# Maxima copied in two halves, each waited for by its own score product, and the second layer's first down product moved behind q and v

## The chip, the cores and the metric

The kernel runs on one core of a Trainium2 chip. The metric is the device time of one execution in microseconds, lower is better. A measurement is a median of several executions; the profile is of one more.

## What is computed

Two transformer layers over 64 batch elements of 256 tokens with 256 channels and 16 heads of 16 channels. Layer 0 is pre-norm: causal self attention ("sa"), cross attention to 120 context tokens ("ca"), a ReLU feed-forward of width 1024. Layer 1 is cross attention only, with a normalised context and a mask, then a GELU feed-forward. Cut to what matters:

```python
h = layer_norm(x, ln1_g, ln1_b)
x = x + mha(h, h, h, ..., causal=True)            # layer 0, "sa"
h = layer_norm(x, ln2_g, ln2_b)
x = x + mha(h, encoder_output, encoder_output, ..., causal=False)   # "ca"
h = layer_norm(x, ln3_g, ln3_b)
x = x + relu(h @ ffn_w1 + ffn_b1) @ ffn_w2 + ffn_b2
...                                                # layer 1
q = (layer_norm(x) @ q_w); k, v = layer_norm(context) @ kv_w
attn = softmax(where(mask, neg, q k^T * scale)); x = x + (attn @ v) @ proj_w + proj_b
x = x + gelu(layer_norm(x) @ fc1_w + fc1_b) @ fc2_w + fc2_b
```

## The kernel before

Each layer is a loop over 32 turns, and a turn works on two batch elements, one in each of two slots. The work of an element is a list of steps (`("k", "ca")`, `("max", "ca", 1, 2)`, `("down", 0)` and so on), and the list is cut in two, `phase1` and `phase2`. While one slot does phase 2 (next element's norms and projections, feed-forward), the other does phase 1 (attention). `merge` interleaves the two lists by the numbers of `RUNS`: so many steps of phase 2, so many of phase 1, and so on. Every engine walks the same merged list in order and does its own share of each step, so RUNS sets the order on TensorE, VectorE, ScalarE and the DMA queue alike. In what follows "A" is the slot in phase 2 and "B" the one in phase 1.

Matmul inputs are split into a high and a low part (`_hi`, `_lo`): ScalarE copies the high part out of PSUM, VectorE subtracts it to get the low part, and the product step takes 12 matmuls. The `q` and `k` products are split in the same way and then laid out by head with DMAs from SyncE's queue: six for k (line 548), then three each for the two halves of q (line 536). The next max step waits for k and for the first half of q.

Attention: the step `max` computes scores into PSUM on TensorE, and VectorE reduces each tile to negated row maxima `neg` (line 823). The step `c` transposes the maxima (line 1007), and ScalarE copies them into eight extra rows of the query tile `qs` (line 638), so that the step `scores` (lines 1022 and after) yields scores with the maximum already taken off; ScalarE then takes the exponential (line 661), `weighted` multiplies by v (line 1057), `heads` copies the sums out (line 668), `turned` transposes them (line 1067), and `o_t`, `o_proj` are the output projection. A score step writes two PSUM banks in cross attention and three in self attention. Each slot has three PSUM banks in a ring (`take_bank`), so a product waits until the job three before it in its slot has been read.

The copy of the maxima and the wait for it:

```python
act.activation(v.qs[rows...][:, what[2], :, :], bank_of(v, what)[rows, 0:SEQ]....to_broadcast([8, RANKS, SEQ]), ACT.Copy).then_inc(v.c_ready.sem, 1)
...
if g % 2 == 0:
    pe.wait_ge(v.c_ready.sem, v.c_ready.value(seq, (a, g // 2), turns_ago(("c", a, g // 2), what)))
for n in range(score_jobs(a)):
```

## Time and profile before

| | |
|---|---|
| median of three executions | 5549.19 us (5546.02 to 5550.2) |
| the profiled execution's own time | 5546.99 us |
| its span, first to last instruction | 5545.2 us |
| TensorE (PE) busy | 5152.1 us, 93% |
| VectorE (DVE) busy | 3291.9 us, 59% |
| ScalarE (ACT) busy | 3246.6 us, 59% |
| GpSimd (POOL) busy | 531.4 us, 10% |
| mean granted TensorE clock | 0.970 |

PE is the TensorE matmul queue; SPq is SyncE's DMA queue. An engine counts as busy from an instruction's start to its end; matmuls overlap each other, so the start of one and the start of the next say more than their durations. Steady work of layer 0 runs from about 200 to 3200 us, that of layer 1 from about 3500 to 5450 us.

### The profile page before, as it was taken

What the parts mean: (1) busy time and instruction counts of PE and PEld (TensorE: products, weight loads), DVE (VectorE), ACT (ScalarE), POOL (GpSimd) and SP (SyncE); (2) the same over time, 40 slices, a digit from 0 to 9 for tenths busy, and PEclk for the clock granted to TensorE, in tenths of its full rate; (3) what the DMA queues carried; (4) which work ended last, traced back from release to release, by engine and by line L of the source; (5) the groups of instructions that cost most, each with busy time, mean ns of one, the idle gap of its engine ahead of it and who ended that gap; (6) DMA issues with size and microseconds to landing.
All of it is one profiled execution on the core that took longest, in us unless ns stands there. A gap on an engine that the chain in (4) does not pass through costs nothing. (4 is left out here: it accounts for less than half of the span.)

```text
span 5545.2 us, 112524 instructions
## 1 busy us (share of the span) xinstructions
PE 5152.1 (93%) x44572; PEld 4654.6 (84%) x44572; DVE 3291.9 (59%) x7521; ACT 3246.6 (59%) x6976; POOL 531.4 (10%) x588
## 2 busy tenths in 40 slices
PE   4999999999999999999999986999999999999998
PEld 3888888888888888888888875888888888888888
DVE  5666666666666666666666655555555555555554
ACT  1666566656665566556665652666666666666665
POOL 0000000000000000000000000111111111111111
PEclk7999999999999999999999997999999999999999
DMA  4444544454445444454444422222222222222221
GB/s 71 64 65 70 74 67 65 66 74 68 66 65 74 71 67 63 72 74 65 66 69 74 65 42 61 59 54 54 57 60 54 58 56 54 56 60 54 57 57 42
DMA packets 449108, 348.49 MB, mean 63 GB/s; under 512 B 164528, under 2 KB 447568, under 8 KB 448592
## 3 DMA queue, kind: packets, MB, share of 16 engines
q1 hardware_dynamic: 448592, 341.30, 37.3%
q8 instruction: 362, 5.93, 0.5%
q14 instruction: 154, 1.26, 0.1%
HBM read 59.00 MB, written 33.55 MB: 17 GB/s over the span
## 5 line engine op out<-in xcount | busy, mean ns | idle before, releaser
L823 DVE TENSOR_REDUCE L_neg<-L_ring 128x4 f32<-128x480 f32 (+2 forms) x1792 | 1112.3, 666 | 151.8 <-PE L_ring L984 94.1
L661 ACT ACTIVATE L_probs<-L_ring 120x512 f32<-120x512 f32 (+1 forms) x1792 | 965.5, 597 | 354.3 <-PE L_ring L1029 196.8
L608 ACT ACTIVATE L_big_hi<-L_ring,L_b 128x256 fp32r<-128x256 f32 x1024 | 432.4, 478 | 547.6 <-PE L_ring L906 533.8
L1022 PE MATMUL L_ring<-L_qs,L_ks 104*120 104x256 f32 (+1 forms) x3072 | 619.3, 301 | 121.0 <-DVE L_neg L823 110.9
L800 DVE TENSOR_TENSOR L_big_lo<-L_split,L_big_hi 128x512 fp32r<-128x512 f32 x512 | 354.7, 693 | 592.5 <-ACT L_split L617 591.6
L1022 PEld LDWEIGHTS L_ring<-L_qs,L_ks 104*120 104x120 f32 (+1 forms) x3072 | 472.6, 194 | 179.7 <-DVE L_neg L823 124.5
L638 ACT ACTIVATE L_qs<-L_ring 8x1024 fp32r<-8x1024 f32 x384 | 390.8, 1018 | 331.5 <-PE L_ring L1007 326.8
L906 PE MATMUL L_ring<-L_ht_hi,L_w_hi 128*128 128x256 f32 x2048 | 523.7, 289 | 0.9 <-ACT L_ht_hi L625 0.9
L906 PE MATMUL L_acc<-L_w_hi,L_big_hi 128*128 128x256 f32 x2048 | 516.4, 284 | 3.2 <-ACTq L62 2.1
L906 PE MATMUL L_acc<-L_w_lo,L_big_hi 128*128 128x256 f32 x2048 | 511.1, 282 | 0.0
L906 PE MATMUL L_ring<-L_ht_hi,L_w_lo 128*128 128x256 f32 x2048 | 506.9, 281 | 0.0
L1057 PE MATMUL L_acc<-L_probs,L_v 120*32 120x256 f32 (+2 forms) x8192 | 473.5, 360 | 0.6 <-ACT L_probs L661 0.6
L805 DVE SCALAR_TENSOR_TENSOR L_probs<-L_ring,L_qk_b,L_probs 128x256 fp32r<-128x256 f32 (+1 forms) x640 | 261.5, 450 | 346.6 <-ACT L_probs L632 342.3
L632 ACT ACTIVATE L_probs<-L_ring,L_qk_b 128x256 fp32r<-128x256 f32 (+1 forms) x640 | 255.8, 456 | 314.2 <-PE L_ring L906 314.2
L617 ACT ACTIVATE L_split<-L_ring,L_b 128x256 f32<-128x256 f32 x1024 | 430.2, 478 | 3.6
L579 POOL TENSOR_TENSOR L_ln_rstd<-L_ln_rstd,L_minus_half 128x2 f32<-128x2 f32 x192 | 133.8, 697 | 3043.0 <-DVE L_ln_rstd L778 2989.2
L984 PE MATMUL L_ring<-L_ks,L_qs 96*128 96x240 f32 x2048 | 409.5, 298 | 15.2 <-DMA L_qs<-L_probs 14.0
L906 PEld LDWEIGHTS L_acc<-L_w_hi,L_big_hi 128*128 128x128 f32 x2048 | 386.8, 189 | 10.3 <-issue 4.8
L906 PEld LDWEIGHTS L_ring<-L_ht_hi,L_w_hi 128*128 128x128 f32 x2048 | 387.9, 189 | 5.0 <-ACT L_ht_hi L625 1.7
L940 PE MATMUL L_ring<-L_ident,L_z 128*128 128x128 f32 x2048 | 318.9, 278 | 78.5 <-DVE L_z L790 75.6
L906 PEld LDWEIGHTS L_acc<-L_w_lo,L_big_hi 128*128 128x128 f32 x2048 | 385.7, 188 | 5.0
L906 PEld LDWEIGHTS L_ring<-L_ht_hi,L_w_lo 128*128 128x128 f32 x2048 | 389.1, 190 | 0.0
(197 smaller groups left out, 11579.0 us busy)
## 6 DMA issues: line engine op xcount, KB each, us to landing
L_qs<-L_probs SPq DMA_DIRECT2D x1152, 128.0 KB, 4.2
L_ks<-L_probs SPq DMA_DIRECT2D x384, 128.0 KB, 4.9
L_ks<-L_probs SPq DMA_DIRECT2D x768, 60.0 KB, 3.3
L_xin<-in_x SPq DMA_DIRECT2D x64, 256.0 KB, 3.1
middle<-L_x SPq DMA_DIRECT2D x64, 256.0 KB, 2.2
L_xin<-middle SPq DMA_DIRECT2D x64, 256.0 KB, 3.1
out<-L_x SPq DMA_DIRECT2D x64, 256.0 KB, 2.2
L_cin<-in_ctx SPq DMA_DIRECT2D x128, 120.0 KB, 3.0
```

The lines of the kernel that those rows point to most:

```text
L608: last = act.activation(hi[:, at], bank[:, at], ACT.Relu if first else ACT.Gelu, bias=b1[:, column:column + 1])
L617: last = act.activation(v.full[:, at], bank[:, at], ACT.Relu if first else ACT.Gelu, bias=b1[:, column:column + 1])
L638: act.activation(v.qs[rows, :, :].rearrange("p (r t) n -> p t r n", t=KT)[:, what[2], :, :], bank_of(v, what)[rows, 0:SEQ].rearrange("p (a ...
L661: act.activation(probs_of(v, (a, g))[0:rows, 512 * n:512 * n + 512], bank_of(v, (*what, n))[0:rows, :], ACT.Exp, scale=DK ** -0.5).then_in ...
L800: last = dve.tensor_tensor(lo, v.full, hi.bitcast(F32), ALU.subtract)
L805: last = dve.scalar_tensor_tensor(lo[:, at], bank_of(v, job)[:, at], qk_b[:, column:column + 1], hi[:, at].bitcast(F32), ALU.add, ALU.subt ...
L823: dve.tensor_reduce(out, scores, AX.X, ALU.max, negate=True).then_inc(v.maxed.sem, 1)
L906: last = pe.matmul(out, stationary, moving, start=start and n == 0, stop=stop and n == len(sums) - 1)
L940: last = pe.transpose(bank[:, (k * QT + u) * P:(k * QT + u + 1) * P], v.z[:, u, k * P:(k + 1) * P], ident[:, :])
L984: last = pe.matmul(halves[u], qs[:, pair, u * P:(u + 1) * P], ks[:, pair, :, 0:CTX], start=u == 0, stop=not masked and u == 1)
L1022: last = pe.matmul(two[:, i, :], ks[:, pair, e, 0:keys], qs[:, pair, :], start=i == 0, stop=first and a == "ca" and i == 1)
L1057: last = pe.matmul(out, v.v[0:keys, k, 4 * g + j, :], moving, start=k == 0, stop=k == 1 or a == "ca")
```

## The change

There are three edits. The copy of the maxima is made as two ScalarE instructions of half the width, each counted on `c_ready`; a score step's first product waits for the first half and its second product for the second. In layer 1 the step `down 0` of phase 2 moves from before `q` to the head of the feed-forward part, behind `v`. Both tables of RUNS are new, so that steps of the two slots interleave differently.

```diff
@@ RUNS @@
-    [2, 3, 3, 3, 1, 1, 2, 1, 1, 1, 1, 1, 3, 1, 1, 1, 1, 1, 2, 1, 7, 1, 1, 2, 1, 1, 1, 1, 7, 1, 1, 1, 1, 1, 3,
+    [1, 1, 1, 2, 3, 3, 1, 1, 2, 1, 1, 1, 3, 4, 4, 1, 7, 1, 2, 3, 2, 1, 7, 1, 1, 1, 2, 1, 2, 2, 3, 2, 2, 1, 5,
...
@@ layer @@
-        phase2 = [("prefetch",)] + next_context + [("mask",)] + next_x[:2] + next_qkv[:2] + next_x[2:] + down[0] + \
-            next_qkv[2:4] + [("bias", "qn")] + next_qkv[4:] + woven([up[2], down[1], up[3], down[2], down[3]], early)
+        phase2 = [("prefetch",)] + next_context + [("mask",)] + next_x[:2] + next_qkv[:2] + next_x[2:] + \
+            next_qkv[2:4] + [("bias", "qn")] + next_qkv[4:] + \
+            woven([down[0], up[2], down[1], up[3], down[2], down[3]], early)
...
-            v.c_ready = signal("c_ready", "act", events("c"))
+            v.c_ready = signal("c_ready", "act", [(what, (*what[1:], half)) for what, _ in events("c") for half in range(2)])
...
-                    act.activation(v.qs[rows, :, :].rearrange("p (r t) n -> p t r n", t=KT)[:, what[2], :, :],
-                                   bank_of(v, what)[rows, 0:SEQ].rearrange("p (a n) -> p a n", a=1)
-                                   .to_broadcast([SCORE_ROWS - PRODUCT_ROWS, RANKS, SEQ]), ACT.Copy)\
-                        .then_inc(v.c_ready.sem, 1)
+                    for half in range(2):
+                        ranks = slice(half * RANKS // 2, (half + 1) * RANKS // 2)
+                        act.activation(v.qs[rows, :, :].rearrange("p (r t) n -> p t r n", t=KT)[:, what[2], ranks, :],
+                                       bank_of(v, what)[rows, 0:SEQ].rearrange("p (a n) -> p a n", a=1)
+                                       .to_broadcast([SCORE_ROWS - PRODUCT_ROWS, RANKS // 2, SEQ]), ACT.Copy)\
+                            .then_inc(v.c_ready.sem, 1)
...
-                    if g % 2 == 0:
-                        pe.wait_ge(v.c_ready.sem, v.c_ready.value(seq, (a, g // 2), turns_ago(("c", a, g // 2), what)))
                     for n in range(score_jobs(a)):
+                        if g % 2 == 0 and n < 2:
+                            pe.wait_ge(v.c_ready.sem, v.c_ready.value(seq, (a, g // 2, n),
+                                                                      turns_ago(("c", a, g // 2), what)))
```

What the tables do to the order is seen from what stands on the engines. Place one is TensorE in layer 1, in the middle of the feed-forward of A: the transposes of B's second heads (L1067 before, L1072 after), then what stands up to the transposes of B's attention output (`o_t`, L940 before, L944 after) and behind them. Before:

```order
L1067 MATMUL L_ring<-L_ident,L_heads 128x128 x4
L906 MATMUL L_ring<-L_ht_hi,L_w_hi 128x256
L906 MATMUL L_ring<-L_ht_hi,L_w_lo 128x256
L906 MATMUL L_ring<-L_ht_hi,L_w_hi 128x256
L906 MATMUL L_ring<-L_ht_hi,L_w_lo 128x256
L906 MATMUL L_ring<-L_ht_hi,L_w_hi 128x256
L906 MATMUL L_ring<-L_ht_hi,L_w_lo 128x256
L906 MATMUL L_ring<-L_ht_hi,L_w_hi 128x256
L906 MATMUL L_ring<-L_ht_hi,L_w_lo 128x256
L906 MATMUL L_ring<-L_ht_lo,L_w_hi 128x256 x4
L940 MATMUL L_ring<-L_ident,L_z 128x128 x4
L906 MATMUL L_ring<-L_ca_o_hi,L_big_hi 128x256
```

After:

```order
L1072 MATMUL L_ring<-L_ident,L_heads 128x128 x4
L910 MATMUL L_acc<-L_w_hi,L_big_hi 128x256
L910 MATMUL L_acc<-L_w_lo,L_big_hi 128x256
L910 MATMUL L_acc<-L_w_hi,L_big_hi 128x256
L910 MATMUL L_acc<-L_w_lo,L_big_hi 128x256
L910 MATMUL L_acc<-L_w_hi,L_big_hi 128x256
L910 MATMUL L_acc<-L_w_lo,L_big_hi 128x256
L910 MATMUL L_acc<-L_w_hi,L_big_hi 128x256
L910 MATMUL L_acc<-L_w_lo,L_big_hi 128x256
L910 MATMUL L_acc<-L_w_hi,L_big_lo 128x256 x4
L944 MATMUL L_ring<-L_ident,L_z 128x128 x4
L910 MATMUL L_ring<-L_ht_hi,L_w_hi 128x256
```

Behind the transposes `o_t` stood the output projection (`L_ca_o`) itself; now the product `up 2` (`L_ht`, `L_w`) stands between them, and `down 0` (`L_acc`) has taken the place of `up 2`.

Place two is ScalarE in layer 1 from the copy of the second maxima (L638 before, L642 after) on; L668 and L672 copy the heads, L661 and L665 are exponentials, L632 and L634 the high parts of k (128x120) and q (128x256). Before:

```order
L638 ACTIVATE L_qs<-L_ring 8x4x256
L668 ACTIVATE L_heads<-L_acc 128x512
L661 ACTIVATE L_probs<-L_ring 120x512 x2
L632 ACTIVATE L_probs<-L_ring,L_qk_b 128x120 x2
L661 ACTIVATE L_probs<-L_ring 120x512 x2
L625 ACTIVATE L_nt_hi<-L_ring 128x256 x2
L632 ACTIVATE L_probs<-L_ring,L_qk_b 128x256 x2
```

After:

```order
L642 ACTIVATE L_qs<-L_ring 8x2x256 x2
L672 ACTIVATE L_heads<-L_acc 128x512
L665 ACTIVATE L_probs<-L_ring 120x512 x2
L634 ACTIVATE L_probs<-L_ring,L_qk_b 128x120 x2
L627 ACTIVATE L_nt_hi<-L_ring 128x256 x2
L665 ACTIVATE L_probs<-L_ring 120x512 x2
L634 ACTIVATE L_probs<-L_ring,L_qk_b 128x256 x2
```

The copy is now two of half the width, and the second pair of exponentials stands behind the copies of the normalised input instead of ahead of them.

Place three is TensorE in layer 0, where A's cross attention (`L_qs`, `L_ks` with 240 and 120 columns) meets B's weighted sums (L1057 before, L1062 after). Before:

```order
L1022 MATMUL L_ring<-L_qs,L_ks 120x256 x4
L1007 MATMUL L_ring<-L_ident,L_neg 104x128 x2
L984 MATMUL L_ring<-L_ks,L_qs 128x240 x2
L1057 MATMUL L_acc<-L_probs,L_v 32x256 x4
L1057 MATMUL L_acc<-L_probs,L_v 32x128 x4
L984 MATMUL L_ring<-L_ks,L_qs 128x240 x2
L1022 MATMUL L_ring<-L_qs,L_ks 120x256 x4
L1057 MATMUL L_acc<-L_probs,L_v 32x256 x4
L1057 MATMUL L_acc<-L_probs,L_v 32x128 x4
L929 MATMUL L_ring<-L_ident,L_cin 128x120 x2
```

After:

```order
L1027 MATMUL L_ring<-L_qs,L_ks 120x256 x4
L1011 MATMUL L_ring<-L_ident,L_neg 104x128 x2
L988 MATMUL L_ring<-L_ks,L_qs 128x240 x4
L1027 MATMUL L_ring<-L_qs,L_ks 120x256 x4
L1062 MATMUL L_acc<-L_probs,L_v 32x256 x4
L1062 MATMUL L_acc<-L_probs,L_v 32x128 x4
L1062 MATMUL L_acc<-L_probs,L_v 32x256 x4
L1062 MATMUL L_acc<-L_probs,L_v 32x128 x4
L1027 MATMUL L_ring<-L_qs,L_ks 128x256 x2
```

Both weighted sums of B, which stood between A's last two max steps and behind A's second score step, now stand together behind that score step.

## Rows read from the trace of the kernel before

**Rows 1.** Busy time by stretch, layer 0, then layer 1; clock and DMA share last.

```profile
core 0: us, PE busy (x) PEld busy (x) DVE busy (x) ACT busy (x) POOL busy (x), PEclk, DMA share, GB/s
500.00:3000.00 2500.00, 2414.15 (x21646) 2153.21 (x21649) 1567.32 (x3441) 1507.08 (x3290) 167.91 (x199) 1.00 0.47 69
3500.00:5450.00 1950.00, 1815.81 (x15262) 1686.47 (x15261) 1096.83 (x2634) 1197.82 (x2520) 287.06 (x293) 0.96 0.26 56
```

**Rows 2.** Waits of PE in layer 1, 3500 to 5450 us: total, times, longest.

```profile
PE L_ring L1022 <- DVE L_neg L823: 104.1, 59, 1.8
PE L_ring L906 <- ACT L_big_hi L625: 27.5, 58, 0.5
```

**Rows 3.** Timeline of PE, layer 1: first score product of three elements in succession.

```profile
4639.27 0.50 PE L1022 MATMUL L_ring<-L_qs,L_ks 104*120 104x256 f32 x2 [1.77 <-DVE L_neg L823]
...
4672.84 0.51 PE L1022 MATMUL L_ring<-L_qs,L_ks 104*120 104x256 f32 x2 [1.76 <-DVE L_neg L823]
...
4705.28 0.62 PE L1022 MATMUL L_ring<-L_qs,L_ks 104*120 104x256 f32 x2 [1.77 <-DVE L_neg L823]
```

**Rows 4.** Busy time and granted clock behind the first two of those stalls.

```profile
4640.80:4643.80 3.00, 3.00 (x18) 2.65 (x21) 1.41 (x3) 1.46 (x4) 0.47 (x1) 0.50 0.00 0
4673.00:4676.00 3.00, 2.85 (x22) 2.58 (x23) 2.52 (x7) 1.86 (x4) 0.56 (x1) 1.00 0.00 0
```

**Rows 5.** Timeline of PE, layer 1: start us, busy us, instruction.

```profile
4610.26 1.07 PE L1057 MATMUL L_acc<-L_probs,L_v 120*32 120x256 f32 x16
4611.26 0.32 PE L906 MATMUL L_ring<-L_ct_hi,L_ca_k_hi 128*128 128x120 f32 x1
...
4615.14 0.60 PE L940 MATMUL L_ring<-L_ident,L_z 128*128 128x128 f32 x4
4615.50 0.36 PE L906 MATMUL L_acc<-L_w_hi,L_big_hi 128*128 128x256 f32 x1
...
4622.30 0.60 PE L940 MATMUL L_ring<-L_ident,L_z 128*128 128x128 f32 x4
4623.38 0.39 PE L906 MATMUL L_ring<-L_ca_o_hi,L_big_hi 128*128 128x256 f32 x1 [0.47 <-ACT L_big_hi L625]
```

**Rows 6.** Timeline of ACT at the same place: the copy of the second maxima.

```profile
4610.74 1.02 ACT L638 ACTIVATE L_qs<-L_ring 8x1024 fp32r<-8x1024 f32 x1
4611.78 0.60 ACT L668 ACTIVATE L_heads<-L_acc 128x512 f32<-128x512 f32 x1
```

**Rows 7.** Group of ACT copies of 512 columns: busy us, mean ns.

```profile
L668 ACT ACTIVATE L_heads<-L_acc 128x512 f32<-128x512 f32 x384 | 230.0, 599 | 62.2 <-PE L_acc L1057 58.8
```

**Rows 8.** Timeline of SyncE's DMA queue, layer 1: q transfers of two elements.

```profile
4619.10 4.66 SPq L536 DMA_DIRECT2D L_qs<-L_probs  x6
...
4685.28 3.83 SPq L536 DMA_DIRECT2D L_qs<-L_probs  x6
```

**Rows 9.** Second and third q transfer of the first: issue to landing.

```profile
L536 SPq DMA_DIRECT2D L_qs<-L_probs x2: 602/603/604, 4620.6 to 4621.2; - x2
...
DMA to landing us min/median/max: 3.3/3.5/3.6
```

**Rows 10.** Timeline of PE: the max product that waits for them, same two elements.

```profile
4624.96 0.43 PE L984 MATMUL L_ring<-L_ks,L_qs 96*128 96x240 f32 x2
...
4691.04 0.39 PE L984 MATMUL L_ring<-L_ks,L_qs 96*128 96x240 f32 x2
```

**Rows 11.** Timeline of ACT, layer 0: exponentials, heads of B, A's second maxima.

```profile
2045.76 2.56 ACT L661 ACTIVATE L_probs<-L_ring 128x512 f32<-128x512 f32 x5 [0.31 <-PE L_ring L1025]
...
2050.36 0.60 ACT L668 ACTIVATE L_heads<-L_acc 128x512 f32<-128x512 f32 x1
...
2053.55 1.02 ACT L638 ACTIVATE L_qs<-L_ring 8x1024 fp32r<-8x1024 f32 x1
```

**Rows 12.** Timeline of PE, layer 0, same element.

```profile
2047.16 0.47 PE L984 MATMUL L_ring<-L_ks,L_qs 96*128 96x240 f32 x2
...
2052.16 0.67 PE L940 MATMUL L_ring<-L_ident,L_z 128*128 128x128 f32 x4 [0.30 <-DVE L_z L790]
...
2054.63 0.72 PE L1022 MATMUL L_ring<-L_qs,L_ks 104*120 104x256 f32 x4
```

**Rows 13.** Timeline of DVE, layer 0: the normalised input of the next element.

```profile
2051.60 0.74 DVE L790 TENSOR_SCALAR L_z<-L_xin,L_ln_mv,L_ln_rstd 128x256 f32<-128x256 f32 x2 [0.81 <-POOL L_ln_rstd L579]
```

More of the change, by code:

```diff
@@ L77 @@
 RUNS = [
[3 rows of a table removed]
+    [1, 1, 1, 2, 3, 3, 1, 1, 2, 1, 1, 1, 3, 4, 4, 1, 7, 1, 2, 3, 2, 1, 7, 1, 1, 1, 2, 1, 2, 2, 3, 2, 2, 1, 5,
+     2, 2, 1, 4, 1, 6],
+    [0, 3, 2, 1, 1, 2, 2, 2, 1, 2, 1, 1, 1, 1, 4, 1, 1, 2, 2, 1, 1, 1, 1, 2, 1, 2, 3, 1, 5, 1, 1, 1, 1, 1, 1,
+     4],
 ]
@@ L374, in reading_done @@
                 return v.x_ready, "ffn"
-            return {"v": (v.v_ready, job[1]), "max": (v.maxed, job[1:]), "c": (v.c_ready, job[1:]),
+            return {"v": (v.v_ready, job[1]), "max": (v.maxed, job[1:]), "c": (v.c_ready, (*job[1:], 1)),
                     "scores": (v.exp_done, job[1:]), "turned": (v.oq_ready, job[1:]),
```

2 rows, old and new, of the table RUNS are left out of this document.

## The prediction, made before the changed kernel had run

> **What bounds the kernel now.** I read busy time by layer first, because the two layers have different loops. TensorE is busy 97% of the time in layer 0 (2414 of 2500 us) and 93% in layer 1 (1816 of 1950 us); no other engine passes 63% [rows 1]. So TensorE's order of work is the path, and a change to an order can win only what TensorE waits. Next I read its waits in layer 1. Two recur with every element: the first score product waits 1.76 us (104.1 us in 59 times), and the output projection waits 0.47 us (27.5 us in 58 times) [rows 2]. Third, the clock. Layer 0 has full clock (2.4 GHz); layer 1 has 0.96 on average [rows 1]. Behind the first of two equal stalls the granted clock is 0.50 (1.2 GHz) for the whole stretch shown, behind the second it is 1.00 [rows 4]. The element with the slow spell takes 33.57 us from stall to stall (4639.27 to 4672.84), the one without 32.44 (to 4705.28) [rows 3]: a spell costs 1.13 us. The stall comes from work that the change leaves alone (two GELU steps on ScalarE, a subtraction and a reduction on VectorE, all at the seam of two turns), so I leave the stall at 1.76 us.
>
> **Layer 1, what is won.** The output projection needs ScalarE's copy of the transposes just ahead of it. From the start of the transposes to the projection 1.08 us pass; where nothing waits the same four transposes are followed after 0.36 (4615.14 to 4615.50) [rows 5]. So 0.72 us are lost per element, 0.47 of them shown as idle time. In the changed order `up 2`, 12 matmuls at a pitch of about 0.12 us, some 1.5 us, stands between them. That is more than the copy needs, and TensorE would do it anyway. Won: 0.72 us per element. If that cover went, the 0.72 would be back.
>
> **Layer 1, what is paid.** (a) Behind the weighted sums stood the k product; now the score step stands there, which needs the copied maxima. TensorE is through at 4611.26 [rows 5]; the copy starts at 4610.74 and takes 1.02 us [rows 6]. A half copy should take 0.60 us, as a copy of 512 columns does [rows 7]; in a run of copies the next starts about 0.1 before the last has ended, so the halves end 0.60 and 1.09 after the start, instead of 1.02 for the whole. The first score product may start at about 4611.40, a wait of 0.14 us; the second, half a microsecond later, finds its half just done. With the copy undivided the wait would be 0.56. In an element without a slow spell TensorE arrives later and waits nearly nothing, so I take 0.10. (b) The transposes of the heads stood two steps later; now they follow the scores at once. The copy of the heads ended at 4612.38 [rows 6] and ends at 4612.45, so TensorE, through at 4612.41, may go on at 4612.50: 0.09 us. (c) The next max step needs k and the first half of q, by DMA. The k product ends 1.7 us later than before, but ScalarE splits it only after the exponentials, so I get its high part 0.15 us later than now. The q product ends 1.2 us earlier. On SyncE's in-order queue, though, the q transfers stand behind the six of k, and they started as soon as those were issued. Nothing lands earlier. I take landing as unchanged, up to 0.15 us later. Now the third q transfer, issued at 4621.2 with 3.3 to 3.6 us to landing, lands by 4624.85 [rows 9], and the max product starts at 4624.96 [rows 10]: 0.1 us in hand. One of its six issues was slow (six in 4.66 us). The next element shown issued its six in 3.83 us, 0.64 apart: the third at 4686.6, landed by 4690.2, used at 4691.04, 0.85 in hand [rows 8 to 10]. TensorE will come 0.5 us earlier. So it waits 0.4 us in elements with a slow issue and not at all in the others; with one element in four of that kind (my guess, since these rows show one of two) I get 0.10 us. Waiting there has behind it only work that TensorE does itself.
>
> Sum for layer 1: 0.72 - 0.10 - 0.09 - 0.10 = 0.43 us per element, for about 62 of 64 elements in steady state: -27 us. Slow spells: three elements in four have one (clock 0.96 [rows 1]; the lengths 33.57 and 32.44 recur so). When the period changes, their share can change. Bounds: none saved and one more (all four), +17 us; two in four, -17 us. I take -5.
>
> **Layer 0, what is paid and won.** The weighted sums of B no longer stand between A's max steps. The last max product needs the bank whose exponential is the fourth of the five from 2045.76, done at 47.83 (pitch 0.49), and the score step needs the fifth, done at 48.32 [rows 11]. TensorE is through with the max step ahead at 47.48 (2047.16 plus 0.32 [rows 12]). It waits 0.40 and then 0.25 us, and the two weighted sums end at 50.5 instead of 50.03. That seems a loss of 0.47; but TensorE now waits for the normalised input at 2052.16 (0.30 idle, 0.47 against its pitch) [rows 12], whose VectorE chain (ending in the row at 2051.60 [rows 13]) starts behind the last max reduction. That reduction comes 0.47 us earlier, so the input is there, and the transposes start at 2052.2 as before. Net zero there. What stays is ScalarE's delay: the heads of B need the last weighted sum, and are copied at 50.64 instead of 50.36; after that ScalarE is full, so the copy of A's second maxima starts at 53.88 instead of 53.55 [rows 11]. Its halves end at 54.48 and 54.97, the whole now at 54.57, and the scores start at 54.63 now [rows 12]. The first product keeps its time; the second waits for 55.05 instead of starting at 54.9. Behind it TensorE has only its own work, and I find it 0.19 us late at the weighted sums of A. Nothing behind absorbs that. 64 x 0.19 = +12 us. Bounds: zero, and 0.47 x 64 = +30 us if the input does not come earlier.
>
> The moved q split, the swapped first max steps, the swap of `v` and `o_t` in layer 0 change no order on TensorE that ends in a wait, or are hidden behind the twelve reductions that follow: nothing. The second half's 0.07 us before the ring bank is free is hidden by the same reductions.
>
> A page speaks against the halves. The Trainium skill ("ScalarE: Activation LUTs", Rules for kernel authors) budgets about 0.3 us per ACTIVATE plus 0.83 ns per element. By it a half is 0.72 us and both end 1.45 after the start, so the heads would come 0.43 later instead of 0.07. The rows disagree with the fixed part: 1.02 us for 1024 columns and 0.60 for 512 give 0.82 ns a column and 0.18 fixed [rows 6, 7].
>
> **Total.** -27 - 5 + 12 = -20 us on the profiled execution's 5547.0 us: 5527. Its time is 2.2 us under the median, so 5529 us for a median, -0.4%. What a measurement of this kernel can tell from no change is about 0.2%, 11 us.
>
> **Rivals.**
> 1. *The DMA takes it all.* If the first half of q lands as late in every element as at 4624.85, or k's later split pushes it by the full 0.15, the max step waits 0.4 or more each time and layer 1 wins nothing: 5549 + 12 - 5 = 5556, about no change. For it: 0.1 us in hand in one of two elements; against it: the other's 0.85. It decides when the mean in hand is under 0.5 us.
> 2. *Layer 0 loses on ScalarE (slower).* The stall ahead of the last max step stays, and the input is not earlier, since GpSimd's 0.81 us lies in its chain: +0.47 + 0.19 per element, +42 us; with layer 1's -27: 5564. It decides when the transposes of the input start later than now. Against it: the chain starts right behind the reduction.
> 3. *Fewer slow spells, or the stall itself shrinks.* Two or fewer in four, and a layer 0 that loses nothing: 5549 - 27 - 17 = 5505. For it: the period is shorter, so the stalls fall elsewhere; nothing in the rows says which way.
> 4. *Overhead of halves.* Both copies of the heads 0.36 us later, once in each layer: 64 x 0.36 x 2 = +46: 5575. The page above would have it so; the trace's 0.18 us fixed speaks against it.
>
> **Chances.** Forecast 0.50 (own range 5515 to 5543), rival 1 0.20, rival 2 0.12, rival 3 0.15, rival 4 0.03. Range 5505 to 5562. Faster by over 0.2%: most of the forecast (0.41), rival 3 and a little of rival 1: 0.58. Within 0.2%: 0.27. Slower: rivals 2 and 4: 0.15.
>
> **What would show it.** Right: the wait of the output projection for `L_big_hi` is gone; a new wait of max for `L_qs` DMA appears in some elements; 1.76 us at the first score product as before; layer 1 elements of about 32.9 us mean, layer 0 0.2 us longer with a new wait at max in the middle of cross attention, and no wait for `L_z` there. ScalarE busy grows by 384 x 0.18 = 69 us. Wrong: the DMA wait in every element, or layer 0 changed by more than 0.5 us per element, or a clock of layer 1 away from 0.96.

## The result, and the profile after

The changed kernel takes 5505.76 us (median of four, 5498.38 to 5516.61), the kernel before 5547.76: a ratio of 0.9926, 95% interval 0.9908 to 0.9943, or 42 us less. The forecast was 5529, 20 us less than its 5549. The profiled execution is the slowest of the four: 5516.61 us, span 5514.8, so its own gain is 30 us.

First the split by layer. Each pair of rows is an early and a late start of the transposes of the context in a layer, 59 periods apart. Before, layer 0, then layer 1:

```profile
246.57 0.42 PE L929 MATMUL L_ring<-L_ident,L_cin 120*128 120x120 f32 x2
...
3203.36 0.42 PE L929 MATMUL L_ring<-L_ident,L_cin 120*128 120x120 f32 x2
...
3508.02 0.43 PE L929 MATMUL L_ring<-L_ident,L_cz 120*128 120x120 f32 x2
...
5474.37 0.42 PE L929 MATMUL L_ring<-L_ident,L_cz 120*128 120x120 f32 x2 [0.15 <-DVE L_cz L790]
```

After, the same four:

```profile
250.72 0.37 PE L933 MATMUL L_ring<-L_ident,L_cin 120*128 120x120 f32 x2
...
3210.38 0.37 PE L933 MATMUL L_ring<-L_ident,L_cin 120*128 120x120 f32 x2
...
3514.27 0.60 PE L933 MATMUL L_ring<-L_ident,L_cz 120*128 120x120 f32 x2
...
5442.48 0.60 PE L933 MATMUL L_ring<-L_ident,L_cz 120*128 120x120 f32 x2
```

Layer 0's period goes from 50.12 to 50.16 us, layer 1's from 33.33 to 32.68: -0.65 us per element, -38 us in these 59. The gain is layer 1's. Its waits on TensorE, from 3500 to 5450 us (total, times, longest), against [rows 2]:

```profile
PE L_ring L1027 <- DVE L_neg L827: 111.6, 60, 1.9
PE L_ring L988 <- DMA L_qs<-L_probs: 13.9, 24, 1.5
PE L_ring L1011 <- DVE L_neg L827: 5.8, 25, 0.2
PE L_ring L1027 <- ACT L_qs L642: 1.5, 7, 0.3
```

The wait of the output projection for `L_big_hi` is gone. The stall at the first score step is there, 1.86 us each. The wait for the q transfers, which came twice before (0.5 us), comes in 24 elements. A short wait of the transposes of the maxima (L1011) for VectorE is new, in 25 elements. The wait for the half copies (L642) is nearly nothing, and none for the copied heads is listed. Busy time and clock, layer 0, then layer 1, against [rows 1]:

```profile
500.00:3000.00 2500.00, 2413.50 (x21626) 2161.67 (x21625) 1564.71 (x3437) 1509.14 (x3487) 167.90 (x199) 1.00 0.45 69
3500.00:5450.00 1950.00, 1816.62 (x15563) 1695.27 (x15562) 1118.16 (x2687) 1229.25 (x2689) 293.00 (x299) 0.97 0.26 57
```

The next rows are four stalls in succession, as in [rows 3], with one score product that doesn't wait (4650.43) between them, and then the 12 us behind the start of the first three:

```profile
4588.64 0.35 PE L1027 MATMUL L_ring<-L_qs,L_ks 104*120 104x256 f32 x1 [1.85 <-DVE L_neg L827]
...
4620.26 0.47 PE L1027 MATMUL L_ring<-L_qs,L_ks 104*120 104x256 f32 x2 [1.87 <-DVE L_neg L827]
...
4650.43 0.40 PE L1027 MATMUL L_ring<-L_qs,L_ks 104*120 104x256 f32 x2
...
4652.93 0.35 PE L1027 MATMUL L_ring<-L_qs,L_ks 104*120 104x256 f32 x1 [1.86 <-DVE L_neg L827]
...
4684.55 0.47 PE L1027 MATMUL L_ring<-L_qs,L_ks 104*120 104x256 f32 x2 [1.86 <-DVE L_neg L827]
...
4587.10:4599.10 12.00, 10.23 (x96) 9.04 (x100) 8.34 (x23) 9.01 (x20) 2.54 (x3) 1.00 0.04 12
4618.70:4630.70 12.00, 10.44 (x83) 9.51 (x84) 8.34 (x23) 8.78 (x19) 2.55 (x3) 0.86 0.01 3
4651.38:4663.38 12.00, 10.22 (x96) 9.03 (x100) 8.34 (x23) 9.01 (x20) 2.54 (x3) 1.00 0.04 12
```

The row at 4650.43 shows which product stalls. It is the first product of the step and starts at once; the second one, 2.50 us behind it, needs the bank of a max product and waits for VectorE's reduction of it. The prediction and [rows 2, 3] call the stalled one the first score product; it is the second of the first score step, before and after.

Periods of 31.62, 32.67 and 31.62 us: without a slow spell (a stretch at the lower granted clock) 0.82 less than the 32.44 of before, with one 0.90 less than the 33.57. The second stall has the spell: a mean clock of 0.86 over 12 us is about 3.4 us at 0.50 (1.2 GHz), the same length in every spell of both kernels. Such a stretch read behind every stall gives 45 spells in 59 elements before and 35 in 60 after.

Where the 0.82 lie is seen on TensorE from the transposes `o_t` (L944) to the max step, which answers [rows 5, 10]. The rows are the transposes, the last products of `up 2`, the first of the projection, and the max product:

```profile
4602.62 0.60 PE L944 MATMUL L_ring<-L_ident,L_z 128*128 128x128 f32 x4
...
4604.02 0.64 PE L910 MATMUL L_ring<-L_ht_lo,L_w_hi 128*128 128x256 f32 x4
4604.49 0.28 PE L910 MATMUL L_ring<-L_ca_o_hi,L_big_hi 128*128 128x256 f32 x1
...
4605.93 0.39 PE L988 MATMUL L_ring<-L_ks,L_qs 96*128 96x240 f32 x2
```

`up 2` ends and the projection starts with no idle time. From there to the max step it is 1.44 us, where before it was 1.58 (4623.38 to 4624.96 [rows 5, 10]). So a wait costs more than its idle time here, and the 0.14 us more is called its tail below. ScalarE at the copied maxima, which answers [rows 6]:

```profile
4592.30 1.07 ACT L642 ACTIVATE L_qs<-L_ring 8x512 fp32r<-8x512 f32 x2
...
4593.94 1.09 ACT L665 ACTIVATE L_probs<-L_ring 120x512 f32<-120x512 f32 x2
4596.08 0.61 ACT L634 ACTIVATE L_probs<-L_ring,L_qk_b 128x120 fp32r<-128x120 f32 x2 [1.06 <-PE L_ring L910]
4596.59 0.66 ACT L627 ACTIVATE L_nt_hi<-L_ring 128x256 fp32r<-128x256 f32 x2
```

Two halves take 1.07 us where the whole took 1.02. Note the last rows: the exponentials of `scores 2` are through before the k product ends, so the copies of the normalised input (L627) stand behind nothing else. That will matter.

### The profile page after: what moved, and what is told of

It is laid out like the page before. It is cut to its first block and busy times, and to the rows that moved or that the text cites. A ratio compares the mean times of both kernels' runs of the same rounds, so it can differ in the third digit from the quotient of the medians.

```text
span 5514.8 us, 113292 instructions
## 1 busy us (share of the span) xinstructions
PE 5122.8 (93%) x44572; PEld 4647.5 (84%) x44572; DVE 3291.0 (60%) x7521; ACT 3259.8 (59%) x7360; POOL 531.1 (10%) x588
## 5 line engine op out<-in xcount | busy, mean ns | idle before, releaser
L665 ACT ACTIVATE L_probs<-L_ring 120x512 f32<-120x512 f32 (+1 forms) x1792 | 958.1, 605 | 256.8 <-PE L_ring L1030 140.7
L1027 PEld LDWEIGHTS L_ring<-L_qs,L_ks 104*120 104x120 f32 (+1 forms) x3072 | 461.1, 191 | 237.3 <-issue 141.8
L642 ACT ACTIVATE L_qs<-L_ring 8x512 fp32r<-8x512 f32 x768 | 411.8, 582 | 333.0 <-PE L_ring L1011 328.3
L1062 PE MATMUL L_acc<-L_probs,L_v 120*32 120x256 f32 (+2 forms) x8192 | 461.9, 360 | 0.6 <-ACT L_probs L665 0.6
L988 PE MATMUL L_ring<-L_ks,L_qs 96*128 96x240 f32 x2048 | 399.3, 293 | 45.2 <-DMA L_qs<-L_probs 27.1
L634 ACT ACTIVATE L_probs<-L_ring,L_qk_b 128x256 fp32r<-128x256 f32 (+1 forms) x640 | 255.5, 454 | 292.3 <-PE L_ring L910 292.3
L832 DVE RECIPROCAL L_rden<-L_ring 128x16 f32<-128x16 f32 x384 | 98.6, 257 | 491.3 <-PE L_ring L1072 484.2
```

What stands on the lines that cost most here:

```text
L634: act.activation(hi[:, t * n:(t + 1) * n], bank[:, t * n:(t + 1) * n], ACT.Identity, bias=qk_b[:, column:column + 1]).then_inc(v.f_ready.s ...
L642: act.activation(v.qs[rows, :, :].rearrange("p (r t) n -> p t r n", t=KT)[:, what[2], ranks, :], bank_of(v, what)[rows, 0:SEQ].rearrange(" ...
L665: act.activation(probs_of(v, (a, g))[0:rows, 512 * n:512 * n + 512], bank_of(v, (*what, n))[0:rows, :], ACT.Exp, scale=DK ** -0.5).then_in ...
L988: last = pe.matmul(halves[u], qs[:, pair, u * P:(u + 1) * P], ks[:, pair, :, 0:CTX], start=u == 0, stop=not masked and u == 1)
L1027: last = pe.matmul(two[:, i, :], ks[:, pair, e, 0:keys], qs[:, pair, :], start=i == 0, stop=first and a == "ca" and i == 1)
L1062: last = pe.matmul(out, v.v[0:keys, k, 4 * g + j, :], moving, start=k == 0, stop=k == 1 or a == "ca")
```

## The experiments

Each was timed in five rounds against the kernel before on the same chip; a ratio is to that kernel. The first four take the change apart.

**The copy undivided.** Both new orders kept, the copy of the changed kernel made one instruction again, with one wait for it ahead of both score products.

```diff
-                    for half in range(2):
-                        ranks = slice(half * RANKS // 2, (half + 1) * RANKS // 2)
-                        act.activation(...[:, what[2], ranks, :], ...)
+                    act.activation(...[:, what[2], :, :], ...)
```

> The changed kernel with the copy of the maxima undivided again (one copy of 1024 columns, both score products wait for its end), both new orders kept. Theory A (the order is what wins, as predicted: the halves only soften the price of putting the score step straight behind the weighted sums): in layer 1 the score step waits up to 0.56 us instead of 0.14, so some 0.3 us more per element in the mean, and in layer 0 the first product of the same step comes 0.5 us later where it waits now; ScalarE has 384 x 0.15 = 58 us less to do. I expect 5506 + 62 x 0.3 + up to 64 x 0.2 = 5525 to 5537 us. Theory B (the fixed part of the two copies costs what the earlier start wins): 5500 to 5510 us, no change against the changed kernel. Theory C (the halves are themselves the larger part of the gain): above 5535 us.

Measured: 5528.74 us, 0.9960 [0.9947, 0.9972]. Waits in layer 1:

```profile
PE L_ring L1024 <- DVE L_neg L825: 106.1, 60, 1.8
PE L_ring L1024 <- ACT L_qs L640: 15.0, 44, 0.6
```

The score step waits 0.34 us in 44 elements where it waited in 7. In the new order the halves are worth 23 us (5528.74 less 5505.76), as theory A had it.

**The halves alone**, in both old orders: to the kernel before is added

```diff
-                    act.activation(v.qs[rows, :, :]...[:, what[2], :, :], ...)
+                    for half in range(2):
+                        act.activation(v.qs[rows, :, :]...[:, what[2], ranks, :], ...)
...
+                        if g % 2 == 0 and n < 2:
+                            pe.wait_ge(v.c_ready.sem, v.c_ready.value(seq, (a, g // 2, n), ...))
```

> The kernel before with only the divided copy and the wait for each half; both old orders and the old place of the first down product. In layer 1 the old order gives the copy another product (k) as cover, so TensorE doesn't wait for it. Theory A (order wins): 5545 to 5555 us; the extra 0.15 us of ScalarE per copy may delay the heads by 0.1 us, which the transposes don't wait for, so no change to +6. Theory C (halves win by themselves): 5520 to 5535 us. Theory D (the overhead of a second instruction hurts ScalarE): above 5560 us.

Measured: 5554.94 us, 1.0006 [0.9997, 1.0015]. No difference: by themselves the halves win nothing and cost nothing that the time can tell. The trace does tell one cost, the stall:

```profile
PE L_ring L1025 <- DVE L_neg L825: 109.5, 59, 1.9
```

That is 1.86 us each. Every traced kernel with the halves and the undivided stall has 1.86, in the old order and in the new one; every one without the halves has 1.76 or 1.77 (104.1 in 59 before, 106.1 in 60 with the undivided copy and the new orders). So the 0.1 us more come with the halves and not with the order. The stalled product is the one that the change gave a second wait, on `c_ready`; that this wait is the reason is likely, but no run separates it from the second copy.

**Halves and layer 1's order**, layer 0's table old.

```diff
 RUNS = [
-    [1, 1, 1, 2, 3, 3, 1, 1, 2, 1, ...],
+    [2, 3, 3, 3, 1, 1, 2, 1, 1, 1, ...],
     [0, 3, 2, 1, 1, 2, 2, 2, 1, 2, ...],
```

> The changed kernel with layer 0's old table: divided copy, layer 1's new order and the moved first down product, layer 0 in the old order. Theory A (layer 0's order is worth nothing, layer 1 carries the whole gain, as the mean periods of the two traces say: layer 0 50.12 to 50.18 us, layer 1 33.33 to 32.68): 5505 us, within 8 us. The prediction's own sum for layer 0 (+12) would give 5494. If layer 0's order did win something which its halves cost again: above 5515.

Measured: 5506.25 us, 0.9923 [0.9909, 0.9936]: the whole gain.

**Halves and layer 0's order**, layer 1 old, as an edit of the changed kernel:

```diff
     [1, 1, 1, 2, 3, 3, 1, 1, 2, 1, ...],
-    [0, 3, 2, 1, 1, 2, 2, 2, 1, 2, ...],
+    [0, 1, 1, 2, 1, 3, 4, 1, 1, 2, ...],
...
-            next_qkv[2:4] + [("bias", "qn")] + next_qkv[4:] + \
-            woven([down[0], up[2], down[1], up[3], down[2], down[3]], early)
+            down[0] + next_qkv[2:4] + [("bias", "qn")] + next_qkv[4:] + \
+            woven([up[2], down[1], up[3], down[2], down[3]], early)
```

> The kernel before with the divided copy and layer 0's new table; layer 1 in the old order. Theory A (layer 0's new order is worth nothing): 5545 to 5555 us. The prediction's sum (+0.19 us per element in layer 0): 5560. If layer 0 had a part in the gain: under 5540.

Measured: 5549.74 us, 1.0000 [0.9991, 1.0009]: nothing. Layer 0's part is zero, not the +12 us of the prediction.

**One exchange alone.** The kernel before, with `o_t` and its split ahead of `up 2`.

```diff
-    [0, 1, 1, 2, 1, 3, 4, 1, 1, 2, 1, 1, 1, 1, 1, 2, 4, 1, 2, 2, 1, 1, 1, 4, 3, 1, 5, 1, 1, 1, 2, 5],
+    [0, 1, 1, 2, 1, 3, 4, 1, 1, 2, 1, 1, 1, 1, 1, 2, 4, 1, 2, 2, 1, 3, 1, 2, 3, 1, 5, 1, 1, 1, 2, 5],
```

> The kernel before with one change in layer 1's order: the transposes o_t of B and their split stand ahead of up 2 of A instead of behind it, so up 2 lies between them and the output projection. Copy undivided, down 0 and everything else in its old place. The prediction gave this term 0.72 us per element, which with no payment would be -45 us: 5505 us. The new trace says that the wait had a tail besides, the step from the projection to the max product took 1.58 us before and 1.44 in the changed kernel: 0.86 us, -53 us, 5497. Against it: the max step comes earlier and waits for the q transfers, whose place in the queue is unchanged; if that takes half of it, 5525.

Measured: 5568.09 us, 1.0033 [1.0021, 1.0046]: slower, which none of the expected numbers allowed. Waits in layer 1:

```profile
PE L_ring L1022 <- DVE L_neg L823: 102.4, 58, 1.8
PE L_ring L940 <- DVE L_z L830: 47.0, 58, 0.8
```

The projection waits no more, but now `o_t` (L940) waits 0.81 us in each element for `L_z`, the sums that VectorE divides after the second transposes of the heads. `up 2` had covered that; pulled away, it covers ScalarE's copy and uncovers VectorE's division. The step is 1.41 us where it was 0.35: 1.06 lost for 0.86 won, and the spells rise to 50 in 58. So the exchange needs a second piece of work, and in the changed kernel that is `down 0`.

**Both covers, without the earlier score step.** The kernel before with `down 0` behind v and the exchange; `scores 3` takes the place of `down 0` ahead of q, `scores 2` stays behind k. The lists before and in this kernel, in steps:

```
-... A k | B scores 2 | B turned 0 | B scores 3 | A normal_t qn | A down 0 | A q ... B turned 1 | A up 2 | B o_t | B o_proj
+... A k | B scores 2 | B turned 0 | A normal_t qn | B scores 3 | A q ... B turned 1 | A down 0 | B o_t | A up 2 | B o_proj
```

> The kernel before with the undivided copy and with only the later half of layer 1's change: down 0 behind v, between the last transposes of the heads and o_t, and up 2 between o_t and the projection; scores 3 fills the place of down 0 ahead of q. The score step of the copied maxima keeps its place behind the k product, the first heads and their transposes keep theirs. It has two covers where the swap alone had one: down 0 lies over VectorE's normalisation of the sums, up 2 over ScalarE's copy. Theory A (these two covers are the change; the halves only mend what moving the score step costs): 0.86 us per element less, 0.25 more of waits for the DMA, a slow spell in fewer elements: 5500 to 5512 us, as the changed kernel or a little better. Theory B (the earlier score step is needed too, for heads and weighted sums later on): above 5525.

Measured: 5532.14 us, 0.9971 [0.9961, 0.9982]. Theory B. Waits in layer 1:

```profile
PE L_ring L1023 <- DVE L_neg L824: 104.2, 59, 1.8
PE L_ring L907 <- DVE L_nt_lo L803: 19.1, 59, 0.4
```

The `L_z` wait is gone, and the q product (L907) waits for the split of the normalised input, which `down 0` had covered: the step takes 2.09 us instead of 1.51, 0.58 lost of 0.86 won. One score step of 1.04 us is no cover here, where the exponentials of `scores 2` stand ahead of the copies on ScalarE. In the changed kernel they don't, since `scores 2` stands ahead of k (the ScalarE rows above), and its list has no wait for `L_nt_lo`. So the chain of causes is: the projection needs `up 2` as cover, `o_t` then needs `down 0`, q then needs ScalarE early, hence `scores 2` ahead of k, and that needs the halves. The first two links are shown by a run each. The last two are shown only together: with the copy undivided the earlier score step exchanges the wait for `L_nt_lo` (19.1 us) for one on the copied maxima (15.0) and wins 3 us, which can't be told from nothing (5532.1 to 5528.7); with the halves it wins 23 more.

**The old start of a turn.** The changed kernel with the first nine steps of layer 1 in the old order.

```diff
-    [0, 3, 2, 1, 1, 2, 2, 2, 1, 2, 1, ...],
+    [0, 1, 1, 2, 1, 3, 3, 2, 1, 2, 1, ...],
```

> The changed kernel with the first nine steps of layer 1's turn in the old order (the normalised context behind the last max step and the score step again, the prefetch earlier). Elements without a slow spell should take the same time (3.92 and 3.93 us from the second max pair to the scores, in the traces of before and after). Theory A (the share of elements with a slow spell, 45 of 59 before and 35 of 60 after, comes from this order): the share goes back to three in four, +11 us, 5517 us. Theory B (the share comes from the length of the period and its variation with the DMA waits): 5506 us, no change.

Measured: 5505.50 us, 0.9917 [0.9903, 0.9930]. No change; 33 spells in 60. The trace of the kernel with layer 1's order alone, whose layer 1 is that of the changed kernel, has 30 where the changed kernel's has 35, so 33 is no difference. The share of spells isn't set by the steps at the seam.

**Transfers of k from ScalarE's queue.** The changed kernel with the four transfers of k's high part issued by ScalarE in layer 1, and taken off SyncE's queue.

```diff
...
+                    if job[0] == "k" and not first:
+                        act.wait_ge(v.f_ready.sem, ...)
+                        for c in (0, 2):
+                            for e in range(2):
+                                act.dma_start(v.ks[...], v.k_hi[...]).then_inc(v.k_loaded.sem, 16)
```

> The changed kernel with the four transfers of k's high part in layer 1 issued from ScalarE's queue instead of SyncE's. SyncE then has two of k and three of q ahead of the first max step instead of six and three. Theory A (the wait of the first max step for q, 13.9 us in 24 times between 3500 and 5450, is the issue time of the queue ahead of it): it is gone, -14 to -20 us, 5490 us. Theory B (a slow issue comes elsewhere instead, or ScalarE pays for the issues with the exponentials behind them): 5500 to 5530.

Measured: 5721.46 us, 1.0311 [1.0297, 1.0325]. Both theories are far off. ScalarE behind the k copies:

```profile
4322.44 2.54 ACTq L643 DMA_DIRECT2D L_ks<-L_probs  x4
4325.02 0.66 ACT L627 ACTIVATE L_nt_hi<-L_ring 128x256 fp32r<-128x256 f32 x2 [2.61 <-issue]
```

An issue costs ScalarE what it costs SyncE, 0.64 us, and the q product behind waits 2.29. The wait for the q transfers is gone from the list, but with the q product 2.29 us later SyncE would have been through with six issues of k as well (3.85 us from 4322.4, and q's begin at 4327.74). So this run doesn't show that the wait is the queue's, and its theory A stays untested.

**The stall itself.** The changed kernel with VectorE's subtraction for `up 1` behind the next turn's first two max steps (the table of layer 1 adapted to it).

```diff
-        phase1 = late + output("ca") + normalise("n2") + [("bias", "n2")] + up[0] + up[1]
-        phase2 = [("prefetch",)] + next_context + ...
+        phase1 = late + output("ca") + normalise("n2") + [("bias", "n2")] + up[0] + up[1][:1]
+        phase2 = up[1][1:] + [("prefetch",)] + next_context + ...
```

> The changed kernel with VectorE's subtraction for up 1 (the last step of a turn) moved behind the next turn's first two max steps in layer 1, so that VectorE reduces these maxima while ScalarE still works at the GELU of up 1. ScalarE's and TensorE's orders are as they were. Theory A (the 1.76 us stall at the first score product is VectorE's: two reductions stand in its queue behind a subtraction that waits for ScalarE's last GELU copy): the reduction ends at about 1.6 us less, the second score product starts that much earlier, but the exponentials behind ScalarE's table load now end last, so that 0.7 of the 1.6 us are left: -43 us, 5463 us, and the stall splits into two shorter ones, behind which fewer slow spells of TensorE's clock stand: up to -30 more. Theory B (ScalarE's table load and exponentials take it all): 5500 to 5510.

Measured: 5440.85 us, 0.9801 [0.9788, 0.9815]; 65 us under the changed kernel. VectorE now reduces two maxima in the time in which it stood waiting for ScalarE's last GELU copy. Waits, then clock of layer 1:

```profile
PE L_ring L988 <- ACT L_probs L665: 56.9, 61, 0.9
PE L_ring L1027 <- DVE L_neg L827: 16.0, 61, 0.3
PE L_ring L1027 <- ACT L_qs L642: 15.2, 57, 0.3
...
3500.00:5400.00 1900.00, 1800.03 (x15713) 1666.75 (x15712) 1117.89 (x2705) 1226.98 (x2710) 293.93 (x300) 1.00 0.27 59
```

The stall of 1.86 is now 0.26 and 0.93 us, two pieces with matmuls between them, and the clock is 1.00: no slow spell is left in the stretch.

**The same edit on the kernel before**, with the undivided copy and both old orders.

```diff
-    [0, 1, 1, 2, 1, 3, 4, 1, 1, 2, ...],
+    [0, 2, 2, 1, 1, 3, 4, 1, 1, 2, ...],
```

> The kernel before, undivided copy and old orders, with only VectorE's subtraction for up 1 moved behind the next turn's first two max steps in layer 1. Theory A (the slow spells come from the 1.76 us stall in either order): the clock of layer 1 is 1.00 here too, the stall is 0.45 us shorter and no element has a spell of 1.1 us: 5550 - 62 x (0.45 + 0.76 x 1.1) = 5470 us. The difference to the changed kernel with the same edit (5441) is then what the change is worth without spells: 30 us, against 0.81 us less time per element minus 0.25 of waits for the DMA in the traces, 35 us. Theory B (the spells are gone only because of the shorter period in the new order): 5500 to 5525.

Measured: 5468.01 us, 0.9855 [0.9842, 0.9869], against 5470 expected. The clock is 1.00 here too, with one spell in 61 elements:

```profile
PE L_ring L984 <- ACT L_probs L661: 55.7, 60, 0.9
PE L_ring L906 <- ACT L_big_hi L625: 27.9, 59, 0.5
...
3500.00:5400.00 1900.00, 1801.02 (x15474) 1653.32 (x15473) 1105.35 (x2670) 1202.19 (x2554) 289.70 (x296) 1.00 0.27 59
```

With next to no spells on either side the change is worth 5468.0 less 5440.9, 27 us. The rest of its 42, some 15 us, is then the spells that it saved; the traces, counted below, say 12. The saving came with the shorter elements. In the traces whose one long stall is the undivided one, the share goes down with the mean length of the elements without a spell: 50 of 58 at 32.71 us (one exchange alone), 45 of 59 at 32.50 (before), 40 of 59 at 32.28 (both covers), 39 of 60 at 32.11 (copy undivided), 35 of 60 at 32.04 (the changed kernel), 33 of 60 at 31.94 (old start), 30 of 60 at 31.89 (layer 1's order alone). The two other kernels with layer 1's old order have 46 and 45 of 59 at 32.49 and 32.52. Why the share goes with the length isn't shown.

**One max step more ahead of the scores.** To the kernel of the late subtraction

```diff
-        n = max_jobs(a) // 2
+        n = max_jobs(a) // 2 + (0 if first else 1)
```

> The kernel of the late subtraction with one more change at the same seam of layer 1: max 1 2 stands ahead of the first score step, so that three max steps precede it and one follows. In the trace of the late subtraction the max step behind the scores waits 0.93 us (56.9 us in 61 times) for the first exponential, which waits for ScalarE's table load. Theory A (that wait is covered by whatever TensorE has to do before it needs the exponential's bank): one max step of 0.45 us more lies ahead, 0.45 us per element less, -28 us: 5413 us. Theory B (the third reduction now delays the second score product as much): 5441, no change.

Measured: 5453.28 us, 0.9829 [0.9815, 0.9842]: 12 us slower than without, which neither theory allowed. ScalarE at the seam:

```profile
4329.84 0.84 ACT L618 ACTIVATE L_split<-L_ring,L_b 128x256 f32<-128x256 f32 x2
4331.31 1.28 ACT L664 ACT_TABLE_LOAD   x1 [0.63 <-PE L_ring L1033]
```

ScalarE idles 0.63 us until the first score product has ended, and only then loads its table: the load stands behind the exponential's wait. A later score product makes a later table. That is one half of the 12 us. The other is the clock: this trace has a slow spell in 6 of 61 elements, each behind a pair of stalls of about 0.28 and 0.98 us, where the kernel of the late subtraction has none. At some 1.05 us each they are 6 us. One of them:

```profile
3854.60:3858.00 3.40, 3.40 (x24) 2.44 (x26) 1.39 (x5) 2.58 (x7) 0.00 (x0) 0.50 0.02 5
```

**The table loaded early.** The last kernel plus one exponential of a single constant behind the last GELU copy.

```diff
+        warm = sb("warm", [1, 1], F32)
...
                     last.then_inc(v.f_ready.sem, 1)
+                    if what == ("split", "up", 1) and not first:
+                        act.activation(warm[:, :], b1[0:1, 0:1], ACT.Exp)
```

> The kernel with the third max step early (5453), with one tiny exponential of a constant, one value wide, issued on ScalarE right behind the last GELU copy of up 1 in layer 1. The trace of that kernel shows the table load of 1.28 us beginning 0.63 us after ScalarE's last GELU copy, when the first score product has ended: the load stands behind the exponential's wait. Theory A (so the early max step lost because it put the score product, and with it the table load, 0.5 us later): the load now begins at once, and with some 0.2 us for the tiny exponential 0.4 us per element are won: 5453 - 62 x 0.4 = 5428 us, under the 5441 of the late subtraction alone. Theory B (the load isn't what the first exponential waits for in the end, or it is loaded a second time): 5450 or more.

Measured: 5385.54 us, 0.9706 [0.9692, 0.9719]: the fastest of all, 2.9% under the kernel before, and 42 us under the 5428 of theory A. ScalarE at the seam:

```profile
4315.04 0.84 ACT L619 ACTIVATE L_split<-L_ring,L_b 128x256 f32<-128x256 f32 x2
4315.90 1.28 ACT L623 ACT_TABLE_LOAD   x1
4317.19 0.20 ACT L623 ACTIVATE L_warm<-L_b 1x1 f32<-1x1 f32 x1
```

The load follows the GELU copy at once. The mechanism is shown; its size isn't clean. Layer 1's period falls by 0.73 us, of which the seam holds about 0.5 (0.1 of it the 6 spells, which are gone) and shorter waits for the q transfers 0.15. The rest, 0.09, lies in a run of matmuls in which nothing waits. And some 25 us of the 68 are layer 0's, where nothing changed but that the one-value tile is there too (last section).

## Why the prediction was right, and where its sizes were off

*The mechanism.* Right: TensorE's order is the path, the projection's wait goes, layer 1 carries the gain and layer 0 has none. The forecast of 20 us less came from the right term with several sizes wrong, and these added up to the lower edge of the range. So the number was partly luck. 5506 lies outside the forecast's own 5515 to 5543 and 0.8 us inside the whole range, at the 5505 of rival 3, which had a chance of 0.15; its two conditions, fewer spells and a layer 0 that loses nothing, are about what the traces show (35 of 60, and no change). The sign set on layer 1's clock (0.96, and 0.97 was read) failed too, by that same saving of spells.

*Won, 0.72 us per element.* The idle time was as said, and 0.14 more: the first product behind a wait and the one that waits for `L_big_lo` are late too (1.58 against 1.44 us). Won: 0.86. What the prediction missed is why it held. It asked what `up 2` would cover at its new place and not what it had covered at its old one, VectorE's division; the exchange alone is slower than before. The term held because `down 0` had come to stand there.

*Paid, (a) 0.10 and (b) 0.09.* (a) was 0.03 (1.5 us in 7 times). (b) was not paid: no wait for the heads is listed, and the score step and the transposes follow each other with 0.07 us less than before. With the copy undivided (a) would have been 0.25 a mean element, 15.0 us in the stretch; the working behind the 0.56 was right.

*Paid, (c) 0.10.* The queue was read rightly: k's issues and q's stand back to back (3.85 us for six of k, then 3.83 for six of q) and nothing lands earlier.

```profile
4596.72 3.85 SPq L550 DMA_DIRECT2D L_ks<-L_probs  x6
4600.61 3.83 SPq L538 DMA_DIRECT2D L_qs<-L_probs  x6
```

The size failed at the guess of one slow issue in four elements: 24 of 60 waited, 0.58 us each, 0.23 a mean element as idle time and about 0.35 with the tail (from the projection to the max product it is 1.76 us in the mean, where the step without a wait has 1.44, and the next step begins some 0.05 later still). Rival 1 (the transfers take it all) stayed away, since six in ten elements had time in hand.

*The stall, unchanged.* 1.86 us instead of 1.76. The prediction left it alone because the work that it waits for is untouched, and missed that the halves act on the stalled product itself (the halves alone, above). With it and the new wait at L1011, the seam from the first max product to the weighted sums is 0.08 us longer in elements without a spell (6.88 for 6.80).

*Slow spells, -5.* 45 in 59 became 35 in 60: 0.18 of them, 1.05 us each, is 0.19 us per element or 12 us. Together: -0.86 + 0.03 - 0.07 + 0.35 + 0.08 - 0.19 is -0.66; the trace says -0.65. The median gained 12 us more than this execution. The trace with layer 1's order alone, of 5498 us, shows where such a difference can lie: 30 spells, and 9.2 us of waits for the q transfers in 18 times.

*Layer 0, +12.* This step failed, if by little: +0.05 us per element in the traces, and no change that a measurement tells. The waits of layer 0 (500 to 3000 us, after):

```profile
PE L_ring L944 <- DVE L_z L794: 34.9, 50, 1.1
PE L_ring L988 <- ACT L_probs L665: 12.8, 49, 0.5
PE L_ring L995 <- ACT L_qs L642: 11.6, 50, 0.2
```

The exchange was foreseen: the wait for `L_z` came 99 times before, 50.1 us, and now 50 times, which wins 0.30 us per element; the new wait at the max step (L988) pays 0.26, where 0.40 and 0.25 were put down, and ScalarE's delay shows at L995 as 0.06 (8.7 us before). The rest of what was counted, a second half copy that makes a score product 0.19 us late, isn't there: no score product waits for `L_qs` in that list.

*ScalarE, +69 us of busy time.* It is +13 (3246.6 to 3259.8). Halves of 582 ns, not 599, start before the last has ended. The Trainium skill ("ScalarE: Activation LUTs", Rules for kernel authors) gives its 0.3 us fixed for an ACTIVATE whose bias is a pointer operand. The prediction used it for copies that pass no bias, and its estimate of 1.45 us for a pair of halves stands against 1.07 in these rows. So rival 4 rested on a figure for another form of the instruction.

## What to carry to other kernels

When work is moved to cover a wait, ask first what it covers where it stands now. In a tight loop each piece hides something, and a gain may need a ring of moves, none of which pays alone. A stall that comes back in every turn is worth a second look even when the change at hand doesn't touch it: one VectorE step moved behind two others was worth more here than the whole change.

## What was not expected of the hardware

- In layer 1's steady work the granted clock fell to 0.50 for about 3.4 us each time or not at all. Behind the undivided stall of 1.8 us that was so in 30 to 50 of some 60 elements, and with the k transfers on ScalarE also behind the q product's wait of 2.5 us, 30 times in 54. Behind a stall in two pieces with matmuls between them it was rare: none in 61 elements with 0.26 and 0.93 us, one in 61 with 0.16 and 0.93, but 6 in 61 with 0.28 and 0.98. Why a stall of one length is followed by a spell in one element and not in the next isn't settled. The share goes down with the length of the elements; the order of steps at the seam isn't the reason.
- An automatic table load stands behind the wait of the instruction that needs it. 1.28 us, and the next instruction begins 0.01 us later. The Trainium skill ("ScalarE: Activation LUTs", What ACT_TABLE_LOAD costs) counts about 2.66 us with a drain; the load agrees, the drain isn't seen here.
- Four DMA issues hold ScalarE for 2.54 us.
- In the kernel with the early table the periods of layer 0 are 49.78 us instead of 50.19, with the same order of the same instructions and one value more in the memory layout. In all the other traces they lie between 50.10 and 50.19. The last context of the 60 read in layer 0 comes 25 us earlier:

```profile
3208.33 0.37 PE L932 MATMUL L_ring<-L_ident,L_cin 120*128 120x120 f32 x2
```

```profile
3182.99 0.37 PE L935 MATMUL L_ring<-L_ident,L_cin 120*128 120x120 f32 x2
```

The products `L_acc<-L_w_lo,L_big_hi` have a mean of 280 ns there and 283 without it. Whether it is where the tiles lie was not tried and stays open. Until it is, of a difference between two kernels that don't have the same tiles, up to 0.5% (25 of 5453 us) may come from that.
